# Batch 1's expert input one step sooner, and the K|V weight half on SyncE's queue first

**Profile.** One profiled execution on the slowest core, in us unless ns is written; L12 is line 12 of the kernel. 1 busy time (PEld: TensorE's weight loads), 2 busy tenths in 40 slices (PEclk: granted clock), 3 DMA queues, 4 the chain that ended last, 5 costly groups with the idle time before them and its releaser, 6 DMA issues.

```text
span 249.1 us, 3813 instructions
## 1 busy us (share of the span) xinstructions
PE 241.6 (97%) x1159; PEld 199.8 (80%) x1159; DVE 179.5 (72%) x362; ACT 137.1 (55%) x275; POOL 129.1 (52%) x120
## 2 busy tenths in 40 slices
PE   7999999999999999989999999999999999999992
PEld 3788888988888888878878888888888888888892
DVE  3889978778898776657866558788956666666676
ACT  4585861746465655635865555556455454545532
POOL 1912241456568464634566448657465656556522
PEclk9999999999999999999999999999999999999999
DMA  6999920174000043000047005300100000000002
GB/s 214 354 430 424 424 92 3 35 194 119 0 4 0 0 66 105 0 0 3 1 126 204 20 0 85 88 0 21 63 0 0 0 0 0 0 0 0 0 3 86
DMA packets 17783, 19.69 MB, mean 79 GB/s; under 512 B 11112, under 2 KB 14312, under 8 KB 17000
## 3 DMA queue, kind: packets, MB, share of 16 engines
q1 hardware_dynamic: 17192, 18.86, 23.7%
q10 hardware_dynamic: 576, 0.66, 0.8%
HBM read 17.28 MB, written 2.23 MB: 78 GB/s over the span
## 4 chain that ended last, share of the span: by engine, by line
PE 93%; DMA 2%; DVE 2%; ACT 1%; issue 0%; DVEq 0%; ACTq 0%
PE psum L491 53%; PE psum L480 36%; DMA w_att<-in_w_qkvo 2%; PE psum L506 2%; PE psum L680 1%; DVE zL L1358 1%; PE psum L689 1%; DVE split L1290 1%; PE psum L670 0%; ACT zH L918 0%; DVEq L58 0%; ACT split L889 0%; ACT split L960 0%; ACT guH L861 0%; ACT glu L883 0%
## 5 line engine op out<-in xcount | busy, mean ns | idle before, releaser
L410 POOL TENSOR_TENSOR guL<-w_raw,guH 128x512 fp32r<-128x512 f32 x48 | 65.8, 1372 | 77.9 <-ACT guH L861 77.9
L491 PE MATMUL psum<-zH,guH 128*128 128x512 f32 x192 | 75.1, 391 | 0.0
L491 PE MATMUL psum<-zH,guL 128*128 128x512 f32 x192 | 74.7, 389 | 0.0
L480 PE MATMUL psum<-split 128*128 128x512 f32 x258 | 65.7, 390 | 0.0
L1290 DVE TENSOR_TENSOR split<-glu,split 128x512 fp32r<-128x512 f32 x45 | 42.7, 948 | 25.2 <-ACT split L889 25.2
L491 PE MATMUL psum<-zL,guH 128*128 128x512 f32 x192 | 59.2, 389 | 0.0
L480 PEld LDWEIGHTS psum<-split 128*128 128x128 f32 x258 | 48.2, 188 | 10.3 <-issue 0.3
L414 POOL TENSOR_TENSOR split<-w_raw,split 128x256 fp32r<-128x256 f32 x45 | 46.5, 1032 | 13.2 <-ACT split L868 12.8
L889 ACT CAST split<-glu 128x512 fp32r<-128x512 f32 x45 | 28.0, 621 | 28.7 <-DVE glu L1300 26.6
L861 ACT CAST guH<-w_raw 128x512 fp32r<-128x512 f32 (+1 forms) x48 | 29.8, 620 | 24.9 <-PE psum L491 24.9
L491 PEld LDWEIGHTS psum<-zH,guH 128*128 128x128 f32 x192 | 36.0, 188 | 7.6 <-issue 0.3
(11 more groups left out here) (148 smaller groups left out, 231.9 us busy)
## 6 DMA issues: line engine op xcount, KB each, us to landing
w_raw<-in_ffn_w SPq DMA_DIRECT2D x6, 1536.0 KB, 16.4
turned<-comb_rows SPq DMA_DIRECT2D x12, 128.0 KB, 3.1
kv<-comb_rows SPq DMA_DIRECT2D x12, 128.0 KB, 2.9
w_att<-in_w_qkvo SPq DMA_DIRECT2D x3, 256.0 KB, 5.1
x_sb<-in_x SPq DMA_DIRECT2D x3, 256.0 KB, 4.8
out<-att SPq DMA_DIRECT2D x6, 128.0 KB, 1.7
turned<-comb_rows SPq DMA_DIRECT2D x8, 64.0 KB, 2.2
turned_rows<-kv SPq DMA_DIRECT2D x16, 32.0 KB, 1.7
```

Of the source, the lines that this page charges most:

```text
L410: nc.gpsimd.tensor_tensor(guL[:, j, :], w_raw[:, c, 0:GU], guH[:, j, :], ALU.subtract).then_inc(guL_ready, 1)
L480: return nc.tensor.matmul(dst, lhs, rhs, start=start, stop=stop)
L491: mm = nc.tensor.matmul(dst, a, right[second], start=start and n == 0, stop=stop and n == last)
```

**Starting point.**

| what | value |
|---|---|
| time, median of 3 runs | 252.09 us (250.42 to 252.26) |
| profiled execution, its own time | 250.79 us |
| its span | 249.1 us |
| TensorE matmuls (PE) | 241.6 us busy, 97% |
| TensorE weight loads (PEld, beside PE) | 199.8 us, 80% |
| VectorE (DVE) | 179.5 us, 72% |
| ScalarE (ACT) | 137.1 us, 55% |
| GpSimd (POOL) | 129.1 us, 52% |
| chain that ended last | PE 93%, DMA 2%, DVE 2%, ACT 1% |
| granted TensorE clock | 0.998 |

**Task.**

```
x = x + layernorm(attention(layernorm(x)))     # x: 2 x 512 x 256 float32, 16 heads of 16
x = x + layernorm(moe(layernorm(x)))           # 32 experts, 256 -> 96 -> 256, the best 8 per token
attention: Q, K = relu(y Wq + bq), relu(y Wk + bk), each times exp(-pos/512); V = y Wv + bv
           KV = K^T V per head; out = (Q KV) / (Q sum(K) + 1e-6); out Wo + bo   (no softmax over positions)
moe:       probs = softmax(z gate_w^T); top 8, divided by their sum
           y = sum over experts of weight * down(silu(z gate) * (z up))
```

**Change tried.** Batch 1's front tokens are transposed on VectorE in step 8 beside the normalisation (before: step 9), the back tokens in step 9 (before: 10). ScalarE casts the high halves in step 13 (before: 14). VectorE takes the first low half in step 13 between the gate product and its own low half, the second behind it (before: both behind step 14's low half). Routing, choosing, the exponentials and the softmax each come one step sooner. In the head the weight halves are taken in the order 1, 0 by all four engines, and SyncE issues the masks before the back tokens of x.

```
+        HEAD_ORDER = (1, 0)
...
             sp.dma_start(w_att[:, 1, KV], w_qkvo[:, 1, KV]).then_inc(wkv_in[1], 16)
+            sp.dma_start(mats[:, P:], c_mats[:, P:]).then_inc(masks_in, 16)
             sp.dma_start(x_sb[:, 0, 2:4], x0_rows[:, 2:4]).then_inc(x_back_in, 16)
-            sp.dma_start(mats[:, P:], c_mats[:, P:]).then_inc(masks_in, 16)
...
-            for k in range(KD):
-                pool.wait_ge(wkvH_ready, k + 1)
+            for n, k in enumerate(HEAD_ORDER):
+                pool.wait_ge(wkvH_ready, n + 1)
...
-                for k in range(KD):
-                    pe.wait_ge(yH_parts, k + 1)
-                    pe.wait_ge(wkvH_ready, k + 1)
+                for n, k in enumerate(HEAD_ORDER):
+                    pe.wait_ge(yH_parts, n + 1)
+                    pe.wait_ge(wkvH_ready, n + 1)
                     for t in range(2):
-                        product(kv_bank(0, t), zH[:, 0, k, t * P:(t + 1) * P], wH[:, k, KV], k == 0, False)
+                        product(kv_bank(0, t), zH[:, 0, k, t * P:(t + 1) * P], wH[:, k, KV], n == 0, False)
...
-                if s == 15:
+                if s == 14:
                     route(1)
...
-            for k in range(KD):
+            for k in HEAD_ORDER:
                 act.wait_ge(wkv_in[k], 16)
                 nc.scalar.copy(wH[:, k, KV], w_att[:, k, KV]).then_inc(wkvH_ready, 1)
...
-                14: high_input,
+                13: high_input,
             }
-            middle = {17: lambda: exponentials(1)}
+            middle = {16: lambda: exponentials(1)}
...
+            def low_input(k):
+
+                dve.wait_ge(zH_ready, KD + k + 1)
+                nc.vector.tensor_tensor(zL[:, 1, k, :], input_turned[:, k, :], zH[:, 1, k, :], ALU.subtract).then_inc(zL_ready, 1)
...
-            for k in range(KD):
+            for k in HEAD_ORDER:
                 nc.vector.tensor_copy(zH[:, 0, k, 0:2 * P], bank(BANK_TURNED_Y + k)[:, 0:2 * P]).then_inc(yH_parts, 1)
...
+                13: lambda: low_input(0),
             }
             beside = {
...
-                8: lambda: expert_input(1),
-                9: lambda: input_turns(FRONT),
-                10: lambda: input_turns(BACK),
-                14: lambda: low_input(),
-                16: lambda: choose(1),
-                17: lambda: softmax(1),
+                8: lambda: (expert_input(1), input_turns(FRONT)),
+                9: lambda: input_turns(BACK),
+                13: lambda: low_input(1),
+                15: lambda: choose(1),
+                16: lambda: softmax(1),
```

More of the change, by code:

```diff
@@ L539, in first_keys_values @@
                 turn_first((3, 2))
-                for k in range(KD):
-                    pe.wait_ge(wkvL_ready, k + 1)
+                for n, k in enumerate(HEAD_ORDER):
+                    pe.wait_ge(wkvL_ready, n + 1)
                     for t in range(2):
-                        mm = product(kv_bank(0, t), zH[:, 0, k, t * P:(t + 1) * P], wL[:, k, KV], False, k == KD - 1)
-                        if k == KD - 1:
+                        mm = product(kv_bank(0, t), zH[:, 0, k, t * P:(t + 1) * P], wL[:, k, KV], False, n == KD - 1)
+                        if n == KD - 1:
                             mm.then_inc(kv_psum, 1)
```

**After the run.** Change in run time: -0.43%.

The kernel after took 249.9 us (median of 21 executions, 249.24 to 250.68) beside 251.4 us (249.85 to 252.56) for the kernel before: ratio 0.9957, 95% interval 0.9938 to 0.9976, that is 1.1 us less. The profiled execution of the kernel after has a span of 247.9 us; before it was 249.1 us.

A forecast was written before the change was run, and what follows sets the result against it. TensorE, busy in 97% of the span, was taken to set the time. Head 0.5 us plus routing 0.7 us made 1.2 us: from 252.09 to 250.9 us, taken as 250.6 given the lower profiled execution, range 249.0 to 251.7.

The forecast's parts named there:

- the head: At the first product: with weight half 1 first, 0.5 of TensorE's 0.6 us wait for the first weight cast is won.
- the step from 250.9 down to 250.6: Whole kernel: forecast time set below the sum's 250.9 us because the profiled execution, 250.79 us, was under the 252.09 us median.
- the routing wait: Ahead of batch 1's routing product: subtractions done at about 102.3 us, so nearly all of TensorE's 0.7 us wait is won.

The follow-up runs named there:

- the routing wait stretched: The kernel before, with each of batch 1's two input subtractions done twice on VectorE: 255.97 us, ratio 1.0208.
- the issue order alone: The kernel before, with only two lines on SyncE's queue exchanged, masks before the back tokens of x: 250.77 us, ratio 1.0006.
- the order of the halves alone: The kernel before, with only the weight halves taken in the order 1, 0, SyncE's issue order kept: 250.39 us, ratio 0.9993.

**Why the total came out as forecast, and its parts did not.**

The forecast was 250.6 us, or 1.2 us less than before; measured were 249.9 us and 1.1 us less. The range (249.0 to 251.7) held the time. The sum was 0.5 us from the head and 0.7 us from the routing, and both terms were wrong. That the total fits is luck in part, as the last paragraph shows. So was the level: the median of 3 that it started from, 252.09 us, lay in the slower of two groups of times, and the step from 250.9 down to 250.6 rested on one execution.

**The main cause is the routing part alone.** With only batch 1's input, its routing and its softmax moved one step ahead, the kernel's ratio to the kernel before was 0.9956 (0.9937 to 0.9975), the same as with the whole change; with only the head changed (the two halves of the K|V weights taken in the other order, and the masks issued ahead of the back tokens of x) it was 1.0014 (0.9987 to 1.0042).

**The head: 0.5 us forecast, none measured; this step failed.** The forecast took the 0.6 us that TensorE waited for the cast of half 0 of the K|V weights as what every execution pays. It came from one landing: 4.8 us after the issue in the profiled execution. In three later profiles with the head left as it was (the steps moved alone, the routing wait stretched, the routing wait filled) the same half landed after 3.8 to 4.1 us and there was no such wait; in the four runs with one or both edits of the head it landed after 3.6 to 4.0 us. The profiled execution's span, 249.1 us, was itself above the 248.2 to 248.9 us of 24 of the 25 executions of the kernel before at a clock of 0.996 or more. What is left is small: batch 0's attention numerators, a later stage of the head on TensorE, began at 18.37 to 18.46 us in the three profiles with half 1 first, and at 18.45, 18.65 and 18.93 us in the three later ones with the old head (19.04 in that of before). The interval of the head alone allows at most 0.13%, 0.3 us. That half 1 lands first and its cast fits ahead was true, but half 0 comes so soon behind it (landed 3.7 us after its issue, half 1 after 3.5) that the order hardly matters.

**The routing wait: 0.7 us forecast, 0.4 us won; the size was off.** The routing product needs batch 1's input and the two VectorE subtractions that make its low halves. The mechanism held: the input was turned soon enough, ScalarE didn't wait for it, and the routing product moved one step ahead of where it was. But TensorE still waits 0.31 us there (before: 0.72). Both subtractions were to be done when TensorE came. The forecast set their end, 102.3 us, against 102.58 us, TensorE's arrival in a trace that still held the head's wait; with its own 0.5 us for the head TensorE would have come at 102.08 us, so the two terms could not both be had in full. The subtractions ended at 102.31 us, while TensorE, 0.6 us earlier than in the trace before, was due there at 102.0. By the trace, what delays them is GpSimd's work beside them: VectorE's own low half took 1.61 us and the second subtraction 1.22 us while GpSimd's subtractions ran; the same low half took 0.69 us a step later, without one, and the first subtraction, which began before GpSimd's, 0.68 us. The Trainium skill's page "SBUF — State Buffer" (section "SBUF: two separate sides") states that a VectorE operation with two inputs in SBUF and a GpSimd operation that reads SBUF lock each other out of a shared pair of ports. The trace agrees with that: 1.61 and 1.22 us for the two operations that began while a GpSimd subtraction ran, 0.69 and 0.68 us for the two that didn't.

**Not forecast: the softmax's step.** In the down product that follows batch 1's softmax TensorE lost a little, and with the new steps it doesn't. From the chain that ended last (start, us, what), first the kernel before, then the kernel after:

```profile
125.91 1.50 PE psum L480 x6
```

```profile
120.85 1.36 PE psum L481 x6
```

That product took 1.49 to 1.52 us, up to the next product, in the six profiles with the old steps and 1.36 us in the two with the new ones, as the other down products do: 0.14 us. From the start of the down product issued in step 12 to the end of the span there were 154.6 to 154.7 us in the four kernels with the old steps and the plain wait, and 154.1 us in the two with the new steps: 0.6 us at full clock, of which 0.41 + 0.14 are named.

**Not forecast: TensorE's clock.** The wait ahead of routing seems to cost more than itself. In the four kernels with the 0.72 us wait (the kernel before, the head alone, the issue order alone, the order of the halves alone) 25 of 88 executions had a mean clock of 0.990 to 0.992 and took about 1.7 us longer; in the two kernels with 0.31 us it was none of 33. The clocks of the groups, 0.991 and 0.998 at the middle, differ by 0.007, and that share of 250 us is 1.75 us: the lost time is the lost clock. With the wait stretched to 3.0 us it was 6 of 6, and the profile showed where: full clock through the wait and most of the routing product, then, in the four stretches from 111 to 115 us, 0.57, 0.50, 0.50 and 0.72 of it, which costs 1.71 us. So the long stop is shown to be followed by the lower clock. The Trainium skill's page "TensorE: Matmul & The Clock Gate" (section "What's actually happening") states that the clock has the two levels 1.2 and 2.4 GHz, that recent activity of the engine sets it, and that the timing of this doesn't restart with the kernel. The runs agree: 0.50 and 1.00 in the stretches, and with the same kernel a lower clock in one execution and not in the next. That the 0.72 us stop, with the routing product (16 small matmuls) behind it, lowers the clock at the same place is inferred from the share of executions and the equal price, 1.70 and 1.71 us: none of the profiled executions of these kernels shows it, and the two kernels with the shorter stop differ from them in the place of the whole routing part, not in the stop alone. With the wait filled by three spare matmuls it was 1 of 12, which points the same way and is too few to settle it.

The forecast's sum thus came near by errors that nearly cancel: 0.5 us too much for the head and 0.3 us too much for the routing wait, against the 0.14 us of the softmax's step and the clock that it left out. At 14 in 52 executions, 1.7 us of clock is 0.46 us in the mean; with the 0.6 us at full clock that makes 1.06 us, against 1.1 measured. That agreement hangs on the share: where 10 of 21 executions of the kernel before lay in the slower group, the same working gives 1.4 us, beside the 1.5 us between the medians.

**What to carry to other kernels.**

A wait in one trace is one draw: before it is put into a sum, look whether its end hangs on a transfer, and ask a second profile, since the landing of half 0 of the K|V weights, 4.8 us after its issue in the profile of before, was 3.6 to 4.1 us in all seven later profiles. A short stop of a busy TensorE may cost more than its length: the kernels with 0.72 us of waiting lost another 1.7 us in about a quarter of their executions, those with 0.31 us in none. When the times of a kernel lie in two groups, compare the granted clock execution by execution ahead of reading the trace of one of them.

**What the runs showed of the hardware that was not expected.**

- With the stop stretched to 3.0 us the granted clock fell not in the stop but behind it: at 107 to 111 us TensorE first stood and then ran the routing product at full clock, and from 111 to 115 us, fully busy, it ran at 0.57, 0.50, 0.50 and 0.72 of it.
- It also fell where no routing product ran: in the profile of the kernel before TensorE's last matmul, one of 256 columns, ended at 244.3 us, and the stretch from 248 to 249 us had 0.65 of full clock. So small matmuls aren't needed for it.
- With the same stretched stop the time rose by 5.4 us (255.97 beside 250.56 us), more than twice the 2.3 us by which the wait grew; 1.71 us of the rest are the clock of the stretches above, in the fastest of the six executions, and what the slower ones lost besides isn't shown.
- The same 256 KB on the same queue, issued 1.2 us into the span, landed after 3.6 to 4.8 us from one profiled execution to another.
